# Value products by halves of the array's columns, scores by halves of its rows, biases folded into the projections

## The edit

The chunks of the (head, key) rows are cut anew: the short one, of 104 rows, is now the middle one, so that chunks 0 and 1 hold rows of heads 0 to 3 alone and chunks 3 and 4 rows of heads 4 to 7 alone. `attend` multiplies these by 64 columns of the array each, the lower and the upper half in turn, and the middle chunk with all 128. The queries' high and low parts lie in tiles of their own, each in the rows where it was made, and a quarter of the scores is three pairs of 64-row products. The keys go to DRAM in one transfer for each half in place of four, and come back in eight transfers for each batch in place of sixteen. `bk` and `bv` are a 97th row of the weights, against a row of ones; the addition of `bv` on GpSimd falls away. The values are read in three transfers in place of two. The orders of steps of all engines are laid anew around this, `SORTED_BANK` goes from 1 to 0, `LO_ON_POOL` from (1, 3, 4, 5, 6) to (3, 4), and `FOLDED` still names 12 quarters. The core of the diff:

```diff
-ROWS = [min(P, GK - c * P) for c in range(CHUNKS)]
+
+MIDDLE = CHUNKS // 2
+ROWS = [GK - (CHUNKS - 1) * P if c == MIDDLE else P for c in range(CHUNKS)]
+ROW0 = [sum(ROWS[:c]) for c in range(CHUNKS)]
...
-    k_dram = nc.dram_tensor("k_dram", (2, 2 * GROUPS, HR, BATCHES * KEYS), F32).ap()
+    k_dram = nc.dram_tensor("k_dram", (P, 2 * GROUPS, BATCHES * KEYS), F32).ap()
...
-        q_stack = sb("q_stack", [P, 2, GROUPS, 2, SEQ], F32R, scope=att)
-        k_hi2 = sb("k_hi2", [P, 2, 2 * GROUPS, HH, KEYS], F32R, scope=att)
-        k_lo1 = sb("k_lo1", [P, 2, GROUPS, HH, KEYS], F32R, scope=att)
+        q_sb = [sb(f"q_{n}", [P, 2, GROUPS, SEQ], F32R, scope=att) for n in ("hi", "lo")]
+
+        k_own = sb("k_own", [P, 2, 2 * GROUPS, HH, KEYS], F32R, scope=att)
...
-                for m in range(2):
-                    for n in range(2):
-                        sp.dma_start(k_dram[m, n * GROUPS:(n + 1) * GROUPS, :, cols].rearrange("g r n -> r g n"),
-                                     k_parts[n * HR:(n + 1) * HR, m, :, cols]).then_inc(k_out[half], 16)
...
-                for h in range(HH):
+                sp.wait_ge(k_out[b // 4], 16)
+                for h in range(HG):
                     rows = slice(h * HEAD_DIM, (h + 1) * HEAD_DIM)
-                    for m in range(2):
-                        to = slice(m * HR + h * HEAD_DIM, m * HR + (h + 1) * HEAD_DIM)
-                        sp.dma_start(k_hi2[to, n, :, h, :].bitcast(F32),
-                                     k_dram[0, :, rows, cols].rearrange("c r n -> r c n")).then_inc(k_in[n], 16)
-                        sp.dma_start(k_lo1[to, n, :, h, :].bitcast(F32),
-                                     k_dram[1, m * GROUPS:(m + 1) * GROUPS, rows, cols].rearrange("c r n -> r c n")
-                                     ).then_inc(k_in[n], 16)
+                    sp.dma_start(k_own[rows, n, :, h % HH, :].bitcast(F32), k_dram[rows, :, b * KEYS:(b + 1) * KEYS]
+                                 ).then_inc(k_in[n], 16)
...
             def queries_lo(b):
...
-                pool.drain()
-                for h in range(2):
-                    rows, other = slice(h * HR, (h + 1) * HR), slice((1 - h) * HR, (2 - h) * HR)
-                    ins = nc.gpsimd.tensor_tensor(q_stack[other, b % 2, :, h, :], q32[rows, :, :],
-                                                  q_stack[rows, b % 2, :, h, :], ALU.subtract)
-                    pool.drain()
-                ins.then_inc(q_lo, 1)
+                nc.gpsimd.tensor_tensor(q_sb[1][:, b % 2, :, :], q32[:, :, :], q_sb[0][:, b % 2, :, :], ALU.subtract
+                                        ).then_inc(q_lo, 1)
...
-                for h in range(2):
-                    rows = slice(h * HR, (h + 1) * HR)
-                    ins = nc.scalar.activation(q_stack[rows, b % 2, :, h, :], q32[rows, :, :], ACT.Copy)
-                ins.then_inc(q_hi, 1)
+                nc.scalar.activation(q_sb[0][:, b % 2, :, :], q32[:, :, :], ACT.Copy).then_inc(q_hi, 1)
...
             def keys(half, g):
...
                 for k in range(CKC):
-                    ins = mm(to, wk_sb[:, k, g * P:(g + 1) * P], yT[:, k, half * YH:(half + 1) * YH], k == 0,
+                    rows = slice(0, CK + 1 if k == 0 else CK)
+                    ins = mm(to, wk_sb[rows, k, g * P:(g + 1) * P], yT[rows, k, half * YH:(half + 1) * YH], k == 0,
                              k == CKC - 1)
...
             def scores(b, k):
...
                     tokens = slice(t * P, (t + 1) * P)
-                    for half in range(2):
-                        mm(s_to[:, half, 0:HALF], q_stack[:, b % 2, g, half, tokens],
-                           k_hi2[:, b % 2, half * GROUPS + g, :, :].rearrange("p h k -> p (h k)"), True, False)
-                    for half in range(2):
-                        rows = slice(half * HR, (half + 1) * HR)
-                        ins = mm(s_to[:, half, 0:HALF], q_stack[rows, b % 2, g, half, tokens],
-                                 k_lo1[rows, b % 2, g, :, :].rearrange("p h k -> p (h k)"), False, True)
+                    for n, (qm, km) in enumerate(((0, 0), (1, 0), (0, 1))):
+                        for half in range(2):
+                            rows = slice(half * HR, (half + 1) * HR)
+                            ins = mm(s_to[:, half, 0:HALF], q_sb[qm][rows, b % 2, g, tokens],
+                                     k_own[rows, b % 2, km * GROUPS + g, :, :].rearrange("p h k -> p (h k)"), n == 0, n == 2)
...
             def attend(b, m):
...
-                    for c in range(CHUNKS):
-                        ins = mm(bank[m][:, g * SEQ:(g + 1) * SEQ], v_diag[0:ROWS[c], b % 2, c, g, :],
-                                 pT[0:ROWS[c], g * CHUNKS + c, :], c == 0, c == CHUNKS - 1)
+                    for n in range(MIDDLE):
+                        for half in range(2):
+                            c, cols = half * (MIDDLE + 1) + n, slice(half * HR, (half + 1) * HR)
+                            mm(bank[m][cols, g * SEQ:(g + 1) * SEQ], v_diag[:, b % 2, c, g, cols],
+                               pT[:, g * CHUNKS + c, :], g == 0 and n == 0, False, skip_group_check=True)
+                for g in range(GROUPS):
+                    ins = mm(bank[m][:, g * SEQ:(g + 1) * SEQ], v_diag[0:ROWS[MIDDLE], b % 2, MIDDLE, g, :],
+                             pT[0:ROWS[MIDDLE], g * CHUNKS + MIDDLE, :], False, True, skip_group_check=True)
```

More of the change, by code:

```diff
@@ L50 @@
 ROW = DIM + 1
-V_B1 = 2 * GROUPS
+V_B1 = GROUPS
 VECS = V_B1 + (1 + EXPERTS) * HC
@@ L66 @@
 CHUNKS_SHARED = len(UNITS) * HC
-LO_ON_POOL = (1, 3, 4, 5, 6)
-FOLDED = {0, 2, 11, 12, 15, 16, 19, 23, 26, 27, 28, 31}
-SORTED_BANK = 1
+LO_ON_POOL = (3, 4)
+FOLDED = {0, 2, 7, 11, 12, 15, 19, 21, 23, 26, 27, 28}
+SORTED_BANK = 0
 PE_ORDER = """
[L74 to L87, removed]
@@ new lines @@
+    warm yt.0 yt.1 yt.2 yt.3 vt kp.0.0 kp.0.1 kp.1.0 in.0.0 kp.1.1 vp.0 qy.0.1 vp.1 vp.2 vp.3 in.1.0 sc.0.0
+    sc.0.1 qy.1.1 sc.0.2 sc.0.3 in.2.0 sc.1.0 sc.1.1 tn.0.0.1 qy.2.0 sc.1.2 sc.1.3 tn.0.1.0 in.3.1 tn.0.2.0
+    sc.2.0 tn.0.3.1 tn.0.4.0 qy.3.1 sc.2.1 in.4.0 va.0.1 qy.4.0 sc.2.2 tn.1.0.1 tn.1.1.0 tn.1.2.1 tn.1.3.0
+    sc.2.3 tn.1.4.1 ou.0.0 va.1.1 tn.2.0.0 sc.3.0 in.5.0 ou.1.1 qy.5.0 sc.3.1 tn.2.1.1 tn.2.2.0 tn.2.3.1 sc.3.2
+    tn.2.4.0 n2.0.0.1 va.2.0 in.6.1 h.0.0 h.0.1 sc.3.3 ou.2.0 qy.6.1 y.0.0 tn.3.0.0 sc.4.0 h.0.2 tn.3.1.1 h.0.3
@@ new lines @@
+    in.7.0 h.0.4 y.0.1 sc.4.1 h.0.5 tn.3.2.1 y.0.2 y.0.3 qy.7.0 tn.3.3.1 sc.4.2 h.0.6 tn.3.4.1 y.0.4 y.0.5
+    sc.4.3 va.3.1 h.0.7 sc.5.0 n2.1.0.0 y.0.6 n2.1.1.1 y.0.7 sc.5.1 ou.3.0 h.1.0 h.1.1 tn.4.0.1 tn.4.1.0 h.1.2
+    sc.5.2 tn.4.2.1 h.1.3 y.1.0 h.1.4 tn.4.3.0 sc.5.3 y.1.1 tn.4.4.1 ct.0.0 h.1.5 sc.6.0 va.4.0 ct.1.1 y.1.2
+    h.1.6 tn.5.0.1 ou.4.0 sc.6.1 tn.5.1.1 y.1.3 tn.5.2.0 tn.5.3.1 h.1.7 tn.5.4.0 sc.6.2 y.1.4 y.1.5 va.5.1
+    sc.6.3 n2.2.0.0 y.1.6 n2.2.1.1 y.1.7 ou.5.0 sc.7.0 h.2.0 h.2.1 tn.6.0.1 sc.7.1 tn.6.1.0 h.2.2 tn.6.2.1 h.2.3
@@ L88 @@
+    sc.7.2 tn.6.3.0 tn.6.4.1 y.2.0 sc.7.3 y.2.1 va.6.0 h.2.4 h.2.5 y.2.2 tn.7.0.1 ou.6.0 y.2.3 tn.7.1.1 h.2.6
+    tn.7.2.0 tn.7.3.1 y.2.4 tn.7.4.0 h.2.7 va.7.1 n2.3.0.0 y.2.5 n2.3.1.1 y.2.6 ct.2.0 h.3.0 h.3.1 y.2.7 ct.3.1
+    ou.7.0 h.3.2 y.3.0 h.3.3 y.3.1 h.3.4 h.3.5 y.3.2 h.3.6 y.3.3 h.3.7 y.3.4 y.3.5 n2.4.0.1 y.3.6 ct.4.0 h.4.0
+    h.4.1 y.3.7 h.4.2 h.4.3 oth.1 y.4.0 h.4.4 y.4.1 y.4.2 y.4.3 h.4.5 h.4.6 xst.0 h.4.7 y.4.4 y.4.5 y.4.6 y.4.7
 """
 ACT_ORDER = """
-    yte.0 yte.1 wqhi yte.2 vce yte.3 wohi k32.0.0 khi.0.0 k32.0.1 nm.0 khi.0.1 k32.1.0 tanh khi.1.0 ine.0.0 nm.1
@@ L91 @@
[L91 to L95, removed]
@@ L101 @@
-    te.7.2.1 te.7.3.0 te.7.4.1 he.22 xn2.3 he.23 vae.7.0 n2e.3.0.1 n2e.3.1.0 wh.4 he.24 wh.5 he.25 he.26 he.27
-    he.28 he.29 he.30 he.31 xn2.4 n2e.4.0.0 he.32 he.33 othe.0 he.34 he.35 he.36 he.37 he.38 he.39 xse.1
+    yte.0 yte.1 wqhi yte.2 vce yte.3 nm.0 wohi k32.0.0 khi.0.0 k32.0.1 khi.0.1 k32.1.0 ine.0.0 tanh khi.1.0
+    k32.1.1 nm.1 khi.1.1 vpe.0 q32.0.1 vpe.1 ine.1.0 ex.0.0 ex.0.1 q32.1.1 qe.1 nm.2 ex.0.2 ine.2.0 nm.3 ex.0.3
+    nm.4 wh.0 ex.1.0 q32.2.0 te.0.0.1 qe.2 ex.1.1 te.0.1.0 ine.3.1 nm.5 te.0.2.0 ex.1.2 te.0.3.1 ex.1.3 te.0.4.0
@@ new lines @@
+    q32.3.1 ex.2.0 qe.3 ine.4.0 vpe.2 nm.6 wh.1 vae.0.1 ex.2.1 q32.4.0 te.1.0.1 te.1.1.0 te.1.2.1 ex.2.2
+    te.1.3.0 qe.4 te.1.4.1 ex.2.3 vae.1.1 te.2.0.0 vpe.3 ine.5.0 ex.3.0 nm.7 q32.5.0 xn2.0 te.2.1.1 te.2.2.0
+    ex.3.1 te.2.3.1 te.2.4.0 n2e.0.0.1 ex.3.2 vae.2.0 ine.6.1 he.0 he.1 qe.5 ex.3.3 q32.6.1 te.3.0.0 he.2
+    te.3.1.1 ex.4.0 ine.7.0 he.3 he.4 he.5 te.3.2.1 ex.4.1 te.3.3.1 xn2.1 he.6 te.3.4.1 ex.4.2 qe.6 ex.4.3
+    q32.7.0 vae.3.1 he.7 n2e.1.0.0 n2e.1.1.1 ex.5.0 ex.5.1 he.8 he.9 te.4.0.1 te.4.1.0 he.10 te.4.2.1 he.11
@@ new lines @@
+    ex.5.2 he.12 te.4.3.0 qe.7 ex.5.3 te.4.4.1 he.13 vae.4.0 ex.6.0 he.14 te.5.0.1 te.5.1.1 te.5.2.0 te.5.3.1
+    ex.6.1 he.15 te.5.4.0 ex.6.2 xn2.2 vae.5.1 n2e.2.0.0 n2e.2.1.1 ex.6.3 ex.7.0 he.16 te.6.0.1 he.17 te.6.1.0
```

(78 more changed lines are left out.)

92 lines of the change are left out of this document (32 added, 60 removed).

## What the kernel has to compute

```python
q = heads(layernorm(x) @ wq + bq); k = heads(y @ wk + bk); v = heads(y @ wv + bv)
attn = softmax(q @ k.T / sqrt(16))                # 8 batches, 16 heads, 256 x 77
x = x + tanh(g_xattn) * (merge(attn @ v) @ wo + bo)
xf = layernorm(x)                                 # 2048 tokens
top1 = argmax(softmax(xf @ gate_w.T))             # one of 2 experts
masked = xf[None] * one_hot(top1).T[:, :, None]
routed = sum_e(relu(masked[e] @ w1[e] + b1[e]) @ w2[e] + b2[e])
shared = relu(xf @ sw1 + sb1) @ sw2 + sb2         # hidden width 1024
x = x + tanh(g_ffn) * (routed + shared)
```

## Baseline

| | before |
| --- | --- |
| median of 3 runs | 376.71 us |
| the profiled execution's own time | 378.11 us |
| span in the profile | 376.1 us |
| TensorE matmul, weight load busy | 343.0 us (91%), 310.0 us (82%) |
| VectorE, ScalarE, GpSimd busy | 216.5, 224.9, 213.4 us |
| share of TensorE in the chain that ended last | 62% |
| granted TensorE clock, mean share of full speed | 0.964 |

### Its profile

How to read it: one execution, slowest core, us unless ns; L and a number is a source line. 1 busy time by engine, 2 the same in 40 slices (tenths; PEclk the granted TensorE clock), 3 DMA queues, 4 the chain that set the end, 5 groups by cost and what they waited for, 6 DMA issues and landing times.

```text
span 376.1 us, 7356 instructions
## 1 busy us (share of the span) xinstructions
PE 343.0 (91%) x2341; PEld 310.0 (82%) x2341; DVE 216.5 (58%) x488; ACT 224.9 (60%) x505; POOL 213.4 (57%) x291
## 2 busy tenths in 40 slices
...
## 3 DMA queue, kind: packets, MB, share of 16 engines
...
## 4 chain that ended last, share of the span: by engine, by line
PE 62%; POOL 9%; ACT 8%; issue 7%; DVE 5%; DMA 4%; SPq 2%; POOLq 1%; ACTq 0%; DVEq 0%
PE y_ps L1427 24%; PE h_ps L1427 15%; PE s_ps L1427 9%; PE bank L1427 8%; PE bank L1560 3%; DMA v_rows<-v 2%; SPq L520 2%; POOL hT_lo L692 2%; POOL sorted_dram L683 2%; DMA stage<-in_ctx 2%; ACT xn L942 1%; PE bank L1659 1%; ACT xn L860 1%; POOL probs L664 1%; ACT probs L912 1%
## 5 line engine op out<-in xcount | busy, mean ns | idle before, releaser
L1393 DVE TENSOR_TENSOR hT_lo<-h,hT_hi 128x256 fp32r<-128x256 f32 x72 | 31.8, 442 | 46.4 <-ACT h L1048 41.0
L664 POOL TENSOR_TENSOR probs<-probs,rinv 128x616 f32<-128x616 f32 x32 | 41.0, 1282 | 28.0 <-DVE rinv L1218 27.0
L1045 ACT ACTIVATE hT_hi<-h_ps,vec_cols 128x256 fp32r<-128x256 f32 x36 | 17.1, 476 | 45.6 <-PE h_ps L1427 41.3
L1427 PE MATMUL y_ps<-sw_hi,hT_hi 128*128 128x256 f32 x128 | 38.8, 303 | 3.9 <-POOL hT_lo L692 3.9
L1427 PE MATMUL y_ps<-ew_hi,hT_hi 128*128 128x256 f32 x144 | 41.6, 289 | 0.0
L1427 PE MATMUL y_ps<-ew_hi,hT_lo 128*128 128x256 f32 x144 | 40.3, 280 | 0.0
L1427 PE MATMUL y_ps<-ew_lo,hT_hi 128*128 128x256 f32 x144 | 40.3, 280 | 0.0
L692 POOL TENSOR_TENSOR hT_lo<-h,hT_hi 128x512 fp32r<-128x512 f32 (+1 forms) x25 | 26.8, 1074 | 23.4 <-ACT h L965 23.0
L960 ACT ACTIVATE hT_hi<-h_ps,vec_cols 128x512 fp32r<-128x512 f32 (+1 forms) x40 | 24.2, 604 | 23.1 <-PE h_ps L1427 22.7
L1427 PE MATMUL bank<-pT,v_diag 128*128 128x256 f32 (+1 forms) x160 | 36.5, 383 | 0.5 <-ACT pT L921 0.5
L793 POOL DMA_INDIRECT out<-final,scatter_token x18 | 19.4, 1076 | 30.7 <-DVE final L1412 16.1
...
## 6 DMA issues: line engine op xcount, KB each, us to landing
...
```

The costliest lines, as they stand in the source:

```text
L664: nc.gpsimd.tensor_tensor(pq, pq, rinv[:, b % 2, k, :].unsqueeze(2).to_broadcast([P, HG, KEYS]), ALU.mult).then_inc(p_ready, 1)
L1045: nc.scalar.activation(hT[0][:, c % HB, 0:RTOK], hidden_bank(c % 4)[:, 0:RTOK], ACT.Relu, bias=b1_sb[:, 1 + e, c:c + 1]).then_inc(h_hi, 1)
L1393: nc.vector.tensor_tensor(hT[1][:, c % HB, 0:RTOK], h32[:, c % 2, 0:RTOK], hT[0][:, c % HB, 0:RTOK], ALU.subtract).then_inc(h_lo, 1)
L1427: return nc.tensor.matmul(out_, lhsT, rhs, start=start, stop=stop, **kw)
```

## A guess before measuring

TensorE was taken to bound the part that changes. Value products 8 us less, scores 2.5 more, fewer transfers and GpSimd work 2.5 less: about 8 us less, 368.5 us, range 359 to 378 us.

## Timing with the edit

The kernel now needs 4.9% less time.

The changed kernel takes 359.63 us (median of 4 runs, 358.08 to 360.71); the kernel before, timed beside it, takes 377.85 us (376.33 to 380.07). The ratio is 0.951 with a 95% interval of 0.9445 to 0.9576: 18 us less. The prediction was 368.5 us, with a range from 359 to 378 us.

The account below looks back on a forecast made before the run.

Parts of the forecast that it names:

- Halves of columns overlap as halves of rows do: Value products in `attend`: pairs of column halves run at once, 12 slots of 0.22 us a batch, saving 1.8 us, 14 over eight.
- Each pair exposes 0.05 to 0.1 us of a weight load: Value products: changing halves exposes 0.05 to 0.1 us a pair, leaving about 1.2 us saved a batch, 10 us in all.
- Scores cost 2.5 us more: Scores on TensorE: three pairs of halves take 0.8 us a quarter against 0.71, 2.5 us more over 28 quarters.
- Eight tenths of the saving reach the end: Value products: of 10 us saved, some 8 fall where TensorE is the limit.
- Fewer transfers and less work on GpSimd give 2 to 3 us: First 100 us, where TensorE still waits: fewer transfers, no `bv` addition on GpSimd, one query subtraction for two; 2 to 3 us less.
- The way to a slower time: Pairs drain the array before the next weight load: column pairs 0.4 us each, scores 8.7 us more; near 380 us; slower chance 0.10.

## Review

### Why the prediction was right in direction and short by half

The kernel became faster, as forecast, and the time, 359.63 us, lies at the very edge of the range from 359 to 378 us. The forecast was 8 us less, and 18 us came off. The main cause has three parts, each in a stretch of its own:

- Value products on different halves of the array's columns run at once. A batch takes 2.85 us in place of 4.42, and with all 128 columns put back the kernel took 366.2 us, 7.7 us more.
- The new orders of steps take 5.5 to 5.9 us out of the stretch behind the eighth batch's value products. A wait of 3.9 us of TensorE for GpSimd is gone, and with it a stretch at half the granted clock behind it.
- By themselves the new orders lose as much at the start, where SyncE's queue of transfers holds TensorE up. The rest of the new code wins that back and more: the third batch's value products start at 85.9 us with it and at 95.1 us without, chiefly because keys come in eight transfers a batch and not sixteen (with sixteen again, 92.7 us against 87.2 in the traces, and 368.7 us, 10 us more, in the times).

The traces of six kernels, one execution each, show it. When they start the third batch's value products, and again at the eighth's, all six have done the same steps on TensorE:

| us | third batch's value products start | eighth's start | end | from eighth's to end |
| --- | --- | --- | --- | --- |
| kernel before | 89.25 | 204.18 | 376.1 | 171.9 |
| only the value products changed | 89.64 | 200.98 | 372.1 | 171.1 |
| all of the code changed, old orders | 86.87 | 198.28 | 370.0 | 171.7 |
| only the orders changed | 95.12 | 209.13 | 375.1 | 166.0 |
| changed kernel, value products with 128 columns | 85.87 | 198.91 | 365.1 | 166.2 |
| changed kernel | 87.17 | 192.83 | 359.0 | 166.2 |

The steps of the prediction, one by one:

- **Halves of columns overlap as halves of rows do: right.** It was inferred from two 64-row products lying together in 0.41 us. With all the 64-column products on one half, at the same count and width (most of the attention is then left out of the result), a batch took 4.35 us where it had taken 2.65, and the kernel 368.2 us.
- **Each pair exposes 0.05 to 0.1 us of a weight load, so a batch saves 1.2 us, 10 us in all: a little too low.** A batch saves 1.4 to 1.6 us, about 12 us in all. Taken one by one, the records of the pairs start 0.216 us apart, the price of one whole product, so nothing is exposed from pair to pair. The first two distances at the whole products behind them are 0.31 and 0.32 us in place of 0.216: the change costs some 0.2 us, once for a run of pairs and not for each pair.
- **Scores cost 2.5 us more: they cost the same.** A quarter of three pairs lies within 0.83 us between its neighbours' starts, as did the one pair of 128 rows and one of 64. The prediction allowed each pair up to the 0.34 us of the single pair before and took 0.8 us for a quarter; in a run of pairs the third starts 0.14 us behind the second.
- **Eight tenths of the saving reach the end: near, and by luck.** Of 12 us 7.7 arrive, some 3 us either way. The forecast had 8 of 10, for the part of the kernel in which TensorE is the limit. What the first two batches save is lost in a wait that SyncE's queue and a 9.03 us store of values end. Between the starts of the third and the eighth batch's value products all of it arrives, 7.4 us. That the term came out right is two misses that cancel.
- **Fewer transfers and less work on GpSimd give 2 to 3 us: the largest miss.** With the new orders, everything in the change but the value products is worth 2.9%, 11 us; with the old orders it is worth 1.2%, 4.5 us. The step judged the first 100 us by TensorE's busy time (21.62 of 25 us) and did not ask who ended its waits. In the kernel before SyncE's queue enters the chain only at 65.27 us, with the filling of the sorted rows, and then comes a 9.00 us store of values; its key loads are not in the chain. With the new orders and the old code they are, up to 60.81 us, and there halving their count pays.
- **The orders of steps: not weighed at all.** Alone they give nothing in sum (377.4 us against 377.1), yet without them the changed code took 371.0 us, and the value products alone 374.3 us. TensorE's busy time fell by 11.1 us in that last run and the span by 4.0: orders laid for the old durations turned the rest into waits.
- **The way to a slower time (each pair drains the array; near 380 us): did not happen.** The 0.14 us between the starts of the second and third pair of scores (115.72 and 115.86 us) leave no room for a drain.

So the value products gave 7.7 us where 8 were forecast, and the rest of the code, under the new orders, 11 us where the forecast had 2.5 less for the relief and 2.5 more for the scores. The two add up to about the 18.2 us timed, but that proves little, as the kernel with only the orders changed, from which the 11 us are counted, takes the time of the kernel before. How the 11 us divide is settled only roughly. Undone alone, the key loads take back 10 us by the times but 5 in the trace, which was of the quickest run. The rounding of the queries in halves takes back 3.5 us, with an interval that reaches to nothing. The bias rows and the scores were not undone by themselves.
